# One tile's loop body in another order: five instruction lists and the PSUM turns that follow from them

## The chip, the cores and the metric

The program runs on 1 core of a Trainium2 chip. Its time is in device microseconds (us), the median of several executions. The kernel before took 1951.31 us, the median of 3 runs (1950.91 to 1955.12). The engines are PE (TensorE, the matmuls), PEld (its weight loads), DVE (VectorE), ACT (ScalarE), POOL (GpSimd) and SP (SyncE, which issues all DMAs).

## The reference

x is 64 sequences of 64 positions of 256 numbers. Three layers run one after the other:

```python
x = x + liquid_scan_block(cond_attention(x))
# cond_attention: layernorm, 16 heads of 64 with one shared key and value head, one null key,
#   bias, causal mask, softmax, Wo (1024x256), layernorm
# liquid_scan_block(c): rmsnorm(c) @ in_proj (256x1024) -> x_in, z;  a = sigmoid(silu(x_in) @ A_proj + b)
#   h[t] = a[t] * a_base * h[t-1] + B[t] * x[t];  y = sum_n h * C;  (y + D x) * silu(z) @ out_proj + c
x = x + experts(cond2_attention(x))
# cond2_attention: the same shape with l2-normed queries and keys and a bias from a small MLP
# experts: 8 experts, argmax gate, one-hot sum over all 8 (each 256x256), plus their bias
```

## The kernel before

Two sequences make one tile of 128 partitions, so there are 32 tiles. Each tile passes through three streams: **a** (first attention), **b** (scan) and **c** (second attention, gate and experts). Everything is float32; the products of b and of the experts are made of three float32r matmuls each, for high and low parts (`product`, L615 to L617).

The kernel is software-pipelined by hand. `ORDER` holds one list for each engine: `b.bc@2` in the list of PE means that in iteration i that engine runs step bc of stream b for tile i-2. `iterations` (in `build`) runs the lists: the first 6 iterations and the last 5 are unrolled, the rest is a hardware loop. Before given iterations stands set-up work: on DVE, ACT and PE all weight preparation of b and c stands ahead of iteration 2 (`setup_bc`; DVE has about 41 us of it), on POOL the folding of the bias of c (`fold_bias`, L1595 and L1599) stands ahead of iteration 3. Each engine is strictly in order, and steps wait for each other by semaphores that count results, so that a wait holds up all that stands behind it in the same list.

The 8 PSUM banks are shared by `TURNS`: each bank has a circular list of users, and `a.xt@0>act.xnT` means that the next user may write once ACT has done xnT of that tile. Ahead of each user PE waits for the end of the one before it (`banks.free`).

Steps that the text names, with their lines:

- PE: `xt` (a: L629, b: L726) transposes the normed input; `q0`, `q1` (L658) project queries; `S0`, `S1` (L680) are the scores; `qs` (L668) sums the squares of the queries with 8 products whose moving side is 2 columns wide; `PT0`, `PT1` (L693) transpose the probabilities; `O0`, `O1` (L704); `W` (L712) is the output projection; `kv` (L636, L641). Of b: `x`, `z` (L615 to L617 with w_in), `a` (the same with w_a, and L753), `bc` (the same with w_bc, 12 matmuls that are 32 columns wide), `gt` (L766, L767), `E0` to `E3` (L781), `G` (L772), `m0` to `m3` (L792), `yT` (L800), `out` (L807). Of c: `ct` (L822), `lg`, `oT` (L836), `ex0` to `ex3` (L615 to L617 with w_e), `eb` (L850).
- DVE: `c.S0`, `c.S1` (L1204) read the scores; `xn` (L1143) norms the input; `nh` (L1300, L1302) makes nl_hi and then nl_lo; `BC` (L1310) writes Bt and Ct from the bank of bc; `ac0` to `ac7` (L1387) add up the experts; `t0` to `t3` (L1332); `st2` (L1120 with bank) and `c` (L1250, L1254).
- POOL: `c.addb` (L1534), `addm` (L1543), `norm` (L1549), `c.qsq` (L1529), `dx` (L1567), `u0` to `u3` (L1574), `y0` to `y3` (L1582), `y` (L1588).

The wait that matters for the order of BC: gt waits for Ct, and E0 for nl_lo,

```python
def gt(t):
    pe.wait_ge(*banks.free("b.gt", t))
    pe.wait_ge(*dve.at("Ct", t))
```

and the wait inside nh: nl_lo starts when nl_hi is written.

```python
dve.tensor_copy(nl_parts[0][:, :], nl[:, :]).then_inc(d.done("nh"), 1)
dve.wait_ge(*d.at("nh", t))
dve.tensor_tensor(nl_parts[1][:, :], nl[:, :], nl_parts[0][:, :].bitcast(F32), ALU.subtract)
```

Of the kernel before, what the change touches and what calls it, by code (L numbers as in the profile page):

```python
# [102 lines left out]

ORDER = {
    "pe": """
        b.m3@3 c.eb@5 c.W@4 b.xt@2 a.q0@1 b.yT@3 c.ct@4 b.x@2 c.lg@4 b.out@3 b.z@2 c.oT@4 c.ex0@4
        a.q1@1 a.S0@1 b.xiT@2 c.xt@3 a.S1@1 c.kv@3 c.ex1@4 c.ks@3 c.q0@3 c.q1@3 b.a@2 b.bc@2 a.xt@0
        c.qs@3 c.S0@3 c.S1@3 c.ex2@4 a.PT0@1 a.PT1@1 b.gt@2 b.E0@2 b.E1@2 a.O0@1 a.O1@1 b.E2@2
        b.E3@2 b.G@2 a.W@1 b.m0@2 b.m1@2 c.ex3@4 a.kv@0 c.PT0@3 c.PT1@3 b.m2@2 c.O0@3 c.O1@3""",
    "act": """  # L110
        c.PT1@4 a.rstd2@2 c.O0@4 c.O1@4 b.rms@2 c.rstd2@4 b.xnT@2 c.cT@4 a.q0@1 b.yT@3 c.le@4 b.xe@2
        b.ze@2 b.xs@2 c.rstd@3 a.q1@1 c.xnT@3 b.zs@2 c.ksq@3 b.xiT@2 a.rstd@0 c.kr@3 c.q0@3 c.q1@3
        a.expm@1 a.prob@1 b.ae@2 b.nl@2 c.qr@3 a.xnT@0 c.oT@4 a.PT0@1 a.PT1@1 b.BT@2 b.E0@2 b.E0u@2
        a.O0@1 a.O1@1 c.expm@3 b.E1@2 b.E2@2 c.prob@3 b.E3@2 c.PT0@3""",
    "dve": """
        c.ac7@5 a.st2@2 b.t1@3 a.c@2 b.t2@3 b.t3@3 b.xn@2 c.out@5 c.st2@4 a.K@1 c.c@4 b.yl@2 c.cl@4
        c.lg@4 a.V@1 c.oh@4 a.st@0 b.x1@3 b.xg@2 b.zg@2 c.ac0@4 c.st@3 b.xi@2 c.mk@3 c.xn@3 c.ac1@4
        a.S0@1 a.S1@1 b.zi@2 c.kc@3 c.V@3 c.ks@3 b.xl@2 a.mx@1 a.mk@0 c.K@3 c.ac2@4 a.sub@1 a.xn@0
        c.ac3@4 a.den@1 b.ag@2 c.qs@3 b.nh@2 b.BC@2 c.S0@3 c.S1@3 c.ac4@4 b.CD@2 c.ac5@4 c.mx@3
        c.sub@3 b.Gm@2 c.den@3 b.t0@2 c.ac6@4""",  # L120
    "pool": """
        b.y0@3 b.y1@3 b.y2@3 b.y3@3 b.y@3 b.resid@2 b.dx@2 a.addm@1 c.qsq@3 a.norm@1 c.addb@3
        c.addm@3 b.u0@2 b.u1@2 c.norm@3 b.u2@2 b.u3@2""",
    "sp": """
        c.mask@4 b.xres@3 a.mask@1 a.x@1 c.store@5""",
}
# [1523 lines left out]
```

## Time and profile before

| | |
|---|---|
| median of 3 runs | 1951.31 us |
| the profiled execution | 1950.91 us |
| its span (first to last instruction) | 1949.1 us |
| PE busy | 1814.4 us, 93% |
| DVE busy | 1251.5 us, 64% |
| POOL busy | 883.7 us, 45% |
| ACT busy | 766.2 us, 39% |
| mean granted TensorE clock | 0.932 |

The page gives busy time per engine, then the span in 40 slices with the clock that TensorE was granted in each, then the chain of work that ended last. A time of an instruction is its start in us from the start of the span. Where instructions overlap in a pipeline, the difference of two starts tells more than the duration of one.

### The profile page before, as it was taken

The numbers are of one execution on the slowest core, as the hardware profiler recorded it, in microseconds if no ns is written. First come the engines' busy times: TensorE is split into PE (matmuls) and PEld (weight loads), VectorE is DVE, ScalarE is ACT, GpSimd is POOL, SyncE is SP. The second block draws the span as 40 slices with busy tenths as digits, with TensorE's granted clock in tenths as the row PEclk, the third lists the DMA queues.
The fourth block names the chain that finished last, engine by engine and source line by source line (L and its number), as shares of the span: only waits on it lengthen the run. The fifth ranks groups of instructions, "written<-read, shape, count | busy, mean of one in ns | idle before, by whom it ended". The sixth has DMA issues, their size and how long they took to land.

```text
span 1949.1 us, 37583 instructions
## 1 busy us (share of the span) xinstructions
PE 1814.4 (93%) x11407; PEld 1439.9 (74%) x11407; DVE 1251.5 (64%) x2747; ACT 766.2 (39%) x1783; POOL 883.7 (45%) x552
## 2 busy tenths in 40 slices
...
PEclk9698999999999999999999999999999999999877
...
DMA packets 40185, 26.52 MB, mean 14 GB/s; under 512 B 19786, under 2 KB 38226, under 8 KB 40148
## 3 DMA queue, kind: packets, MB, share of 16 engines
...
q8 instruction: 20, 0.33, 0.1%
q14 instruction: 17, 0.14, 0.0%
...
## 4 chain that ended last, share of the span: by engine, by line
PE 86%; DVE 7%; issue 3%; SPq 2%; POOL 1%; ACT 1%; DVEq 0%; DMA 0%; POOLq 0%
PE bank L712 12%; PE bank L658 9%; PE bank L615 8%; PE bank L680 7%; PE bank L617 7%; PE bank L616 7%; PE bank L704 6%; PE bank L792 6%; PE bank L668 3%; PE bank L693 3%; PE bank L807 3%; PE bank L781 3%; DVE c_xn L1143 2%; PE bank L641 2%; PE bank L636 2%
## 5 line engine op out<-in xcount | busy, mean ns | idle before, releaser
L1582 POOL TENSOR_TENSOR y<-y,u 128x512 f32<-128x512 f32 x128 | 163.1, 1274 | 39.8 <-DVE u L1332 32.3
L1562 POOL TENSOR_TENSOR resid<-xres,a_c 128x256 f32<-128x256 f32 x32 | 26.6, 833 | 292.8 <-DVE x L1340 251.5
L1529 POOL TENSOR_TENSOR c_prob<-c_qT 128x1024 f32<-128x1024 f32 x32 | 85.8, 2680 | 160.7 <-ACT c_qT L923 160.7
L1574 POOL TENSOR_TENSOR u<-xe,Ef 128x512 f32<-128x512 f32 x96 | 125.2, 1319 | 38.6 <-ACT Ef L1042 38.6
L615 PE MATMUL bank<-w_e_hi,cT_hi 128*128 128x512 f32 x256 | 132.7, 518 | 1.2 <-DVE c_c L1387 1.2
L792 PE MATMUL bank<-u,Gm 128*128 128x512 f32 x256 | 127.2, 600 | 3.7 <-DVE Gm L1324 3.7
L1534 POOL TENSOR_TENSOR c_prob<-c_prob,c_bias 128x1024 f32<-128x1024 f32 x32 | 76.7, 2396 | 117.6 <-DVE c_prob L1204 117.6
L658 PE MATMUL bank<-a_xnT,a_wq 128*128 128x128 f32 x1024 | 126.8, 278 | 0.0
L658 PEld LDWEIGHTS bank<-a_xnT,a_wq 128*128 128x128 f32 x1024 | 123.8, 195 | 2.7
L712 PE MATMUL bank<-c_wo,c_prob 128*128 128x256 f32 x512 | 120.7, 390 | 0.0
L1543 POOL TENSOR_TENSOR a_prob<-a_prob,a_mask 128x1024 f32<-128x1024 f32 x32 | 76.4, 2387 | 97.8 <-DVE a_prob L1200 97.8
L658 PE MATMUL bank<-c_xnT,c_wq 128*128 128x128 f32 x1024 | 119.7, 275 | 0.0
L712 PEld LDWEIGHTS bank<-a_wo,a_prob 128*128 128x128 f32 x512 | 97.2, 190 | 28.8 <-issue 14.6
L658 PEld LDWEIGHTS bank<-c_xnT,c_wq 128*128 128x128 f32 x1024 | 117.1, 192 | 0.0
L712 PE MATMUL bank<-a_wo,a_prob 128*128 128x256 f32 x512 | 115.8, 379 | 0.9 <-ACT a_prob L953 0.9
L712 PEld LDWEIGHTS bank<-c_wo,c_prob 128*128 128x128 f32 x512 | 95.9, 192 | 23.5 <-issue 10.6
L680 PE MATMUL bank<-c_K,c_qT 128*64 128x128 f32 x1024 | 112.5, 408 | 0.1
L1332 DVE TENSOR_TENSOR u<-bank,Ef 128x512 f32<-128x512 f32 x128 | 87.8, 687 | 37.1 <-PE bank L792 35.7
L616 PE MATMUL bank<-w_e_lo,cT_hi 128*128 128x512 f32 x256 | 106.9, 418 | 0.0
L1387 DVE SCALAR_TENSOR_TENSOR acc<-bank,oh,c_c 128x256 f32<-128x256 f32 x96 | 46.3, 483 | 93.8 <-PE bank L617 92.8
L617 PE MATMUL bank<-w_e_hi,cT_lo 128*128 128x512 f32 x256 | 106.0, 414 | 0.0
L946 ACT COPY c_qT<-bank 128x512 f32<-128x512 f32 x64 | 34.5, 589 | 179.5 <-PE bank L693 179.5
...
## 6 DMA issues: line engine op xcount, KB each, us to landing
...
```

Source lines behind the costliest of these rows:

```text
L615: pe.matmul(out, lhs[0][:, k, :], rhs[0], start=first, stop=False)
L616: pe.matmul(out, lhs[0][:, k, :], rhs[1], start=False, stop=False)
L617: return pe.matmul(out, lhs[1][:, k, :], rhs[0], start=False, stop=last)
L658: mm = pe.matmul(bank(f"q{half}")[:, m * P:(m + 1) * P], X.wq[:, k, hp * P:(hp + 1) * P], X.xnT[:, k, :], start=k == 0, stop=k == KD - 1)
L680: mm = pe.matmul(bank(f"S{half}")[b * S:(b + 1) * S, m * P:(m + 1) * P], X.qT[:, 4 * half + m, b * S:(b + 1) * S], X.K[:, b, :], start=Tru ...
L704: pe.matmul(bank(f"O{b}")[:, :], X.V[:, b, :], X.PT[:, :, b * S:(b + 1) * S], start=True, stop=True).then_inc(p.done(f"O{b}"), 1)
L712: mm = pe.matmul(bank("W")[:, 0:D], X.OT[:, hp, :], X.wo[:, hp, :], start=hp == 0, stop=hp == HP - 1)
L792: pe.matmul(banks[f"b.m{l}"][:, :], Gm[:, l, :], u[l][:, :], start=True, stop=True).then_inc(p.done(f"m{l}"), 1)
L1332: dve.tensor_tensor(tm[l][:, :], banks[f"b.m{l}"][:, :], Ef[l][:, :], ALU.mult)\
L1529: pool.tensor_tensor(qsq[:, :, :], X.qT[:, :, :], X.qT[:, :, :], ALU.mult)\
L1574: pool.tensor_tensor(u[l][:, :], xi[:, :], (E0u if l == 0 else Ef[l])[:, :], ALU.mult)\
L1582: pool.tensor_tensor(y[:, :], y[:, :], tm[l][:, :], ALU.add).then_inc(g.done(f"y{l}"), 1)
```

## The change

All five lists keep their steps; the lists of PE, ACT, DVE and POOL are written in another order, and `TURNS` with them. Nothing else in the file differs, and the list of SP is the same. `MAX_LAG` is 5 in both, from SP's `c.store@5`. A first look at the lists is misleading: the lags of many steps fall by one (c.eb@5 becomes c.eb@4), but those steps stand at the head of the list before and at its end after, which is the same place in the cycle. What moves against the rest on PE is: ex2 goes ahead of qs; bc goes from behind a to behind c.S1; ex3 goes from behind m1 to behind a.PT1, and a.xt behind it; a.kv goes ahead of a.W; O0 and O1 of a go ahead of E1; m0 follows W directly; yT goes from behind q0 to the end of the iteration, and out ahead of x.

```diff
 ORDER = {
     "pe": """
-        b.m3@3 c.eb@5 c.W@4 b.xt@2 a.q0@1 b.yT@3 c.ct@4 b.x@2 c.lg@4 b.out@3 b.z@2 c.oT@4 c.ex0@4
...
-        c.qs@3 c.S0@3 c.S1@3 c.ex2@4 a.PT0@1 a.PT1@1 b.gt@2 b.E0@2 b.E1@2 a.O0@1 a.O1@1 b.E2@2
...
+        c.xt@3 a.S1@1 c.kv@3 c.ex1@4 c.ks@3 c.q0@3 c.q1@3 b.a@2 c.ex2@4 c.qs@3 c.S0@3 c.S1@3
+        b.bc@2 a.PT0@1 a.PT1@1 c.ex3@4 a.xt@0 b.gt@2 b.E0@2 a.O0@1 a.O1@1 b.E1@2 b.E2@2 b.E3@2
...
+        c.S1@3 a.xn@0 b.nh@2 b.BC@2 c.ac5@4 c.ac6@4 b.CD@2 c.mx@3 c.sub@3 b.Gm@2 c.den@3 c.ac7@4
...
 TURNS = {
     0: """
-        c.ex0@4>dve.ac1 a.S1@1>dve.S1 c.ex1@4>dve.ac3 a.xt@0>act.xnT a.PT1@1>act.PT1 b.G@2>dve.Gm
-        a.kv@0>dve.V1""",
+        c.ks@3>dve.ks b.bc@2>dve.Ct a.xt@0>act.xnT a.kv@0>dve.V1 c.PT0@3>act.PT0 c.W@3>dve.cn""",
```

Bank 0 now goes from bc to a.xt, so that a.xt waits for Ct. (Line numbers of the changed kernel are 2 higher from L490 on.)

On PE, in the last unrolled iteration before the loop, behind step a of the scan (L753 is its last matmul). Before:

```order
L753 MATMUL bank<-decay_bias,bias_ones 128x512
L615 MATMUL bank<-w_bc_hi,xiT_hi 128x32
...
L629 MATMUL bank<-consts,a_xn 128x128 x2
L668 MATMUL bank<-consts,c_prob 128x2 x8
L680 MATMUL bank<-c_K,c_qT 64x128 x16
L615 MATMUL bank<-w_e_hi,cT_hi 128x512
...
L693 MATMUL bank<-consts,a_prob 128x128 x8
L766 MATMUL bank<-consts,Bt 128x128
```

And in the changed kernel:

```order
L755 MATMUL bank<-decay_bias,bias_ones 128x512
L617 MATMUL bank<-w_e_hi,cT_hi 128x512
...
L670 MATMUL bank<-consts,c_prob 128x2 x8
L682 MATMUL bank<-c_K,c_qT 64x128 x16
L617 MATMUL bank<-w_bc_hi,xiT_hi 128x32
...
L695 MATMUL bank<-consts,a_prob 128x128 x8
L617 MATMUL bank<-w_e_hi,cT_hi 128x512
...
L631 MATMUL bank<-consts,a_xn 128x128 x2
L768 MATMUL bank<-consts,Bt 128x128
```

The 32-column matmuls (bc) and a.xt stood between a and qs; now ex2 stands there, and bc comes after the scores.

On DVE, the same iteration, from the sum of a's softmax on. Before:

```order
L1285 TENSOR_SCALAR yT<-yT 128x512
L1190 TENSOR_SCALAR qss<-bank 128x16
L1300 CAST nl_hi<-yT 128x512
L1302 TENSOR_TENSOR nl_lo<-yT,nl_hi 128x512
L1310 TENSOR_TENSOR Bt<-bank,lam_b 128x4x16
L1310 TENSOR_TENSOR Ct<-bank,lam_c 128x4x16
L1204 TENSOR_TENSOR c_prob<-bank,qr 128x512 x2
L1387 SCALAR_TENSOR_TENSOR acc<-bank,oh,c_c 128x256
L1316 TENSOR_TENSOR CD<-bank,consts 128x512
```

And in the changed kernel:

```order
L1192 TENSOR_SCALAR qss<-bank 128x16
L1287 TENSOR_SCALAR yT<-yT 128x512
L1206 TENSOR_TENSOR c_prob<-bank,qr 128x512 x2
L1145 TENSOR_SCALAR a_xn<-a_xin,a_mv,a_rstd 128x256
L1302 CAST nl_hi<-yT 128x512
L1304 TENSOR_TENSOR nl_lo<-yT,nl_hi 128x512
L1312 TENSOR_TENSOR Bt<-bank,lam_b 128x4x16
L1312 TENSOR_TENSOR Ct<-bank,lam_c 128x4x16
L1389 SCALAR_TENSOR_TENSOR c_c<-bank,oh,acc 128x256
L1389 SCALAR_TENSOR_TENSOR acc<-bank,oh,c_c 128x256
```

nh and BC stood ahead of the reads of the scores (c_prob x2), and now stand behind them, with a_xn in front.

At the start, on DVE, where the set-up of b begins (w_in_hi). Before, it follows the softmax of tile 0 directly; in the changed kernel the keys, values and st2 of iteration 1 stand in front of it:

```order
L1236 RECIPROCAL a_rden<-a_den 128x16
L1220 TENSOR_SCALAR a_mask<-a_mask_u 128x64
L1145 TENSOR_SCALAR a_xn<-a_xin,a_mv,a_rstd 128x256
L1161 TENSOR_SCALAR a_K<-bank,nk_col 64x2x64 x2
L1173 TENSOR_TENSOR a_V<-bank,nv_row 64x2x64 x2
L1122 BN_STATS a_st<-bank 128x6
L1125 MEMSET wait_carrier 128x1
L1126 BN_AGGR a_mv<-a_st 128x2
L1412 TENSOR_SCALAR w_in_hi<-xe,norm_w 128x512
```

On POOL, the bias fold of c (c_bias) stood between u3 and y0 of tile 0; in the changed kernel it stands between y3 and y:

```order
L1576 TENSOR_TENSOR u<-xe,Ef 128x512 x3
L1584 TENSOR_TENSOR y<-y,u 128x512 x4
L1597 TENSOR_TENSOR c_bias<-c_bias,c_null_bias 128x1024
L1601 TENSOR_TENSOR c_bias<-c_bias,consts 128x1024
L1590 TENSOR_TENSOR y<-y,ze 128x512
```

## Rows read from the trace of the kernel before

**Rows 1.** The page: busy time by engine, granted clock in 40 slices.

```profile
PE 1814.4 (93%) x11407; PEld 1439.9 (74%) x11407; DVE 1251.5 (64%) x2747; ACT 766.2 (39%) x1783; POOL 883.7 (45%) x552
...
PEclk9698999999999999999999999999999999999877
```

**Rows 2.** Stretches: us, busy us of PE, PEld, DVE, ACT, POOL, PEclk, DMA share, GB/s.

```profile
283.00:1797.00 1514.00, 1497.77 (x9614) 1194.75 (x9613) 1027.97 (x2237) 638.42 (x1483) 740.34 (x459) 0.96 0.03 7
212.00:220.00 8.00, 8.00 (x73) 6.92 (x72) 6.96 (x13) 3.13 (x7) 4.23 (x2) 1.00 0.00 0
1055.00:1062.00 7.00, 7.00 (x49) 6.49 (x49) 4.02 (x11) 1.58 (x5) 2.19 (x2) 0.54 0.00 0
136.00:139.00 3.00, 0.23 (x3) 0.03 (x1) 0.46 (x3) 0.58 (x1) 2.84 (x3) 1.00 0.00 0
```

**Rows 3.** Timeline of PE, one tile: start, us, line, out<-in, count [idle before <-releaser].

```profile
1041.79 0.44 PE L629 MATMUL bank<-consts,c_xn 128*128 128x128 f32 x2 [0.57 <-DVE c_xn L1143]
...
1053.13 0.28 PE L615 MATMUL bank<-w_bc_hi,xiT_hi 128*128 128x32 f32 x1
...
1054.77 2.70 PE L668 MATMUL bank<-consts,c_prob 128*128 128x2 f32 x16
1057.40 3.68 PE L680 MATMUL bank<-c_K,c_qT 128*64 128x128 f32 x32
```

**Rows 4.** Timeline of PE, the same steps in tile 212 to 220 us.

```profile
215.77 1.84 PE L668 MATMUL bank<-consts,c_prob 128*128 128x2 f32 x16
217.54 1.97 PE L680 MATMUL bank<-c_K,c_qT 128*64 128x128 f32 x32
```

**Rows 5.** Timeline of PE in one tile, from the end of the scores on.

```profile
1004.66 0.50 PE L615 MATMUL bank<-w_e_hi,cT_hi 128*128 128x512 f32 x1
...
1006.15 1.03 PE L693 MATMUL bank<-consts,a_prob 128*128 128x128 f32 x8
```

**Rows 6.** Timeline of DVE around the scores of c.

```profile
1001.69 1.16 DVE L1300 CAST nl_hi<-yT 128x512 fp32r<-128x512 f32 x1
1002.89 0.69 DVE L1302 TENSOR_TENSOR nl_lo<-yT,nl_hi 128x512 fp32r<-128x512 f32 x1
...
1004.78 0.69 DVE L1204 TENSOR_TENSOR c_prob<-bank,qr 128x512 f32<-128x512 f32 x1 [0.33 <-PE bank L680]
```

**Rows 7.** Timeline of POOL around them.

```profile
1000.49 2.09 POOL L1549 TENSOR_TENSOR a_prob<-a_prob,a_rden 128x1024 f32<-128x1024 f32 x1 [2.34 <-DVE a_rden L1234]
1005.55 2.40 POOL L1534 TENSOR_TENSOR c_prob<-c_prob,c_bias 128x1024 f32<-128x1024 f32 x1 [2.98 <-DVE c_prob L1204]
1008.03 2.37 POOL L1543 TENSOR_TENSOR c_prob<-c_prob,c_mask 128x1024 f32<-128x1024 f32 x1
```

**Rows 8.** Timelines, DVE beside POOL: at 50 and 1022 us.

```profile
49.90 0.40 DVE L1410 TENSOR_SCALAR w_in_hi<-xe,norm_w 128x512 fp32r<-128x512 f32 x1
50.20 2.12 DVE L1410 TENSOR_SCALAR w_in_hi<-ze,norm_w 128x512 fp32r<-128x512 f32 x1
...
50.06 1.99 POOL L1549 TENSOR_TENSOR a_prob<-a_prob,a_rden 128x1024 f32<-128x1024 f32 x1 [5.64 <-DVE a_rden L1234]
...
1021.91 1.27 POOL L1582 TENSOR_TENSOR y<-y,u 128x512 f32<-128x512 f32 x1 [0.17 <-POOL y L1582]
...
1022.46 1.01 DVE L1254 TENSOR_TENSOR a_c<-a_c,a_g_out 128x256 f32<-128x256 f32 x1
```

**Rows 9.** Timelines of the start: DVE, POOL and PE.

```profile
90.95 0.43 DVE L1120 BATCH_NORM_STATS2 a_st<-bank 128x6 f32<-128x256 f32 x1
...
92.20 0.54 DVE L1250 TENSOR_SCALAR a_c<-bank,a_mv,a_rstd 128x256 f32<-128x256 f32 x1 [0.60 <-ACT a_rstd L893]
...
59.52 3.69 PE L712 MATMUL bank<-a_wo,a_prob 128*128 128x256 f32 x16 [0.87 <-ACT a_prob L953]
...
129.76 2.35 POOL L1599 TENSOR_TENSOR c_bias<-c_bias,consts 128x1024 f32<-128x1024 f32 x1
...
139.17 0.63 PE L800 MATMUL bank<-consts,y 128*128 128x128 f32 x4 [2.95 <-POOL y L1588]
```

More of the change, by code:

```diff
@@ L105 @@
     "pe": """
-        b.m3@3 c.eb@5 c.W@4 b.xt@2 a.q0@1 b.yT@3 c.ct@4 b.x@2 c.lg@4 b.out@3 b.z@2 c.oT@4 c.ex0@4
-        a.q1@1 a.S0@1 b.xiT@2 c.xt@3 a.S1@1 c.kv@3 c.ex1@4 c.ks@3 c.q0@3 c.q1@3 b.a@2 b.bc@2 a.xt@0
-        c.qs@3 c.S0@3 c.S1@3 c.ex2@4 a.PT0@1 a.PT1@1 b.gt@2 b.E0@2 b.E1@2 a.O0@1 a.O1@1 b.E2@2
-        b.E3@2 b.G@2 a.W@1 b.m0@2 b.m1@2 c.ex3@4 a.kv@0 c.PT0@3 c.PT1@3 b.m2@2 c.O0@3 c.O1@3""",
+        a.q0@1 b.xt@2 c.ct@4 b.out@3 c.lg@4 b.x@2 b.z@2 c.oT@4 c.ex0@4 a.q1@1 a.S0@1 b.xiT@2
@@ L110 @@
+        c.xt@3 a.S1@1 c.kv@3 c.ex1@4 c.ks@3 c.q0@3 c.q1@3 b.a@2 c.ex2@4 c.qs@3 c.S0@3 c.S1@3
+        b.bc@2 a.PT0@1 a.PT1@1 c.ex3@4 a.xt@0 b.gt@2 b.E0@2 a.O0@1 a.O1@1 b.E1@2 b.E2@2 b.E3@2
+        b.G@2 a.kv@0 a.W@1 b.m0@2 b.m1@2 c.PT0@3 c.PT1@3 b.m2@2 c.O0@3 c.O1@3 b.m3@2 c.eb@4
+        c.W@3 b.yT@2""",
     "act": """
-        c.PT1@4 a.rstd2@2 c.O0@4 c.O1@4 b.rms@2 c.rstd2@4 b.xnT@2 c.cT@4 a.q0@1 b.yT@3 c.le@4 b.xe@2
-        b.ze@2 b.xs@2 c.rstd@3 a.q1@1 c.xnT@3 b.zs@2 c.ksq@3 b.xiT@2 a.rstd@0 c.kr@3 c.q0@3 c.q1@3
@@ L113 @@
-        a.expm@1 a.prob@1 b.ae@2 b.nl@2 c.qr@3 a.xnT@0 c.oT@4 a.PT0@1 a.PT1@1 b.BT@2 b.E0@2 b.E0u@2
-        a.O0@1 a.O1@1 c.expm@3 b.E1@2 b.E2@2 c.prob@3 b.E3@2 c.PT0@3""",
+        b.rms@2 c.rstd2@4 b.yT@3 c.cT@4 b.xnT@2 a.q0@1 c.le@4 b.xe@2 b.ze@2 c.oT@4 b.xs@2
+        c.rstd@3 a.q1@1 c.xnT@3 b.zs@2 b.xiT@2 c.ksq@3 a.rstd@0 c.kr@3 c.q0@3 c.q1@3 a.expm@1
+        a.prob@1 b.ae@2 c.qr@3 b.nl@2 a.PT0@1 a.PT1@1 b.BT@2 a.xnT@0 b.E0@2 a.O0@1 b.E0u@2
+        a.O1@1 b.E1@2 c.expm@3 b.E2@2 b.E3@2 c.prob@3 c.PT0@3 c.PT1@3 c.O0@3 c.O1@3 a.rstd2@1""",
@@ L115 @@
     "dve": """
[L116 to L120, printed above, removed]
+        a.c@2 c.st2@4 b.xn@2 c.c@4 c.cl@4 b.yl@2 c.lg@4 b.x1@3 c.oh@4 b.xg@2 a.st@0 b.zg@2
```

27 lines of the change are left out of this document (16 added, 11 removed).

## The prediction

> **What bounds the kernel.** I read the page first [rows 1]: PE is busy for 93% of the span and no other engine is over 64%; it is full in every slice but those of the start and the end. Next I took one long stretch of whole tiles [rows 2]: from 283 to 1797 us, in which a.W starts anew 27 times, PE is busy for 1497.8 of 1514.0 us. So a tile takes 1514.0 / 27 = 56.07 us, of which PE idles 16.2 / 27 = 0.60. The timeline shows where: ahead of c.xt, which waits for c_xn (0.57) [rows 3]. The third view is the granted clock. It is 0.96 over that stretch, so some 4% of a tile's time, 2.2 to 2.3 us, is full-speed work that half-speed stretches cost. I looked for the place: at 1055 to 1062 us the clock is 0.54, PE being busy all through [rows 2]. It fell from 2.4 to 1.2 GHz just after bc (12 matmuls of 32 columns, 1053.13 on), a.xt and the start of qs (moving side 2 columns). At the low level qs takes 2.70 and the scores 3.68 us [rows 3]; in the one early tile in which the clock held, 1.84 and 1.97 (clock 1.00) [rows 2, 4]. The difference is 2.57 us. That is three numbers for a tile: 56.07 = 53.2 of work at full speed + 0.60 idle + 2.3 for the low clock.
>
> **The change in the loop.** No instruction comes or goes, so the 53.2 stay. Only waits and the clock can change.
>
> Removed: the low stretch. Ahead of qs now stands ex2 (six matmuls of 512 columns) and not bc and a.xt; the stretch with few columns is shorter by bc's 1.36 us (1054.77 - 1053.13, less some 0.28 for a.xt) [rows 3], and I expect the clock to hold through qs and the scores, as it did in the tile of 212 us [rows 4], whose qs and scores follow each other in the same way. That gives 2.3 us a tile. Removed too: the wait of c.xt. c_xn ran beside POOL's dx; in the new order dx stands behind c.addm. That gives 0.60.
>
> Added: a wait of a.xt, by bank 0, for Ct, and this is the largest term. In the old order BC was done ahead of the scores, and gt followed much later. Now bc comes behind c.S1, and on DVE BC stands behind c.S0, c.S1, a.xn, nl_hi and nl_lo. I count from the end of c.S1 on PE, once for each engine.
>
> PE reaches a.xt after bc (1.36), a.PT0 and PT1 (1.0) and ex3 (1.3 to 1.5 by ex2's 1.49, whose first matmul carries a start-up) [rows 5]: at 3.7 us.
>
> DVE reads the second scores from 0.1 to 0.8 (0.69) [rows 6]. The end of it starts addb on POOL after 0.08 (1005.47 to 1005.55, rows 6 and 7), and addm follows addb without a gap (1007.95 to 1008.03) [rows 7]. So for nearly 5 us POOL is in an instruction that reads SBUF, and DVE has three instructions queued there which read SBUF through it as well. What happens then the trace shows in three places.
> - A DVE instruction that started 0.16 us ahead of POOL's is not held (w_in_hi 0.40); the next one in DVE's list, issued 0.14 after POOL's start, is held until POOL's end and then 0.27 longer (50.20 + 2.12 = 52.32 against 52.05) [rows 8].
> - nl_hi beside norm: it ends at 1002.85, norm at 1002.58 [rows 6, 7]. So nl_hi is held too, and also ends 0.27 later.
> - A tensor_tensor with both inputs in SBUF is held as well: a_c, 1.01 us, ends 0.29 after POOL's y (1023.47 against 1023.18) [rows 8]. It has 256 columns; nl_lo has 512, so I give it 0.55.
>
> In the new order: a.xn starts just ahead of addb and passes (0.4). addb then takes its 2.40 and some 0.1 for having waited, until 3.4. nl_hi is held until then, ends at 3.65 and holds addm up a little. nl_lo needs nl_hi's semaphore; by then addm has been waiting for 0.2 us, so it goes first, and ends at 3.4 + 0.1 + 2.4 + 0.1 = 6.0. nl_lo ends at 6.55, Bt and Ct at 6.8. PE waits from 3.7 to 6.85: 3.1 us. E0's other waits (nl_lo, ac5 by bank 5) end by 7.2, when xt and gt are through, so they add nothing. The bounds: if POOL's addm loses against nl_lo, Ct is there at 4.8 and the wait is 1.1; if a.xn loses against addb as well, all three are held once more, behind dx (1.3): 4.3. I take 3.1, since the three places all show that whoever is issued later waits, and the gaps there (0.14 and 0.16) are those here.
>
> What the new idle time does to the clock has no row of its own. PE idle for 3 us at 136 to 139 us did not bring it down (1.00) [rows 2]; at the start and at the end, where PE waits for single steps (2.95 ahead of yT) [rows 9], the clock is low now and then (9698 and 9877) [rows 1]. Between nothing and a low stretch in each tile as long as today's (2.3) I take the middle, 1.15.
>
> Sum for a tile: + 3.1 + 1.15 - 2.3 - 0.6 = + 1.35 us. The rest of the chains has room: the scores' softmax on DVE ends later by the wait of CD, but PE comes to c.PT0 3 us later too and yT stands no earlier among PE's steps than y of POOL comes, since a.st2 and a.c moved behind t3 on DVE and hold up the u's no more. The new wait is in each iteration from 4 to 31: 28 x 1.35 = + 38 us.
>
> **The start.** DVE began the set-up of b at 49.90, in the shade of tile 0's transposes and a.W, which starts at 59.52 [rows 8, 9]. Now K, V and st2 stand in front, and st2 waits for a.W, which has kv ahead of it. W's start 59.52 and its 3.69 [rows 9], st2's 0.43, and 0.7 for kv (an estimate, by xt's 0.44 and the wait for its copy) make 64.3, so + 14.4. From that go st2 and its rstd, done by then (92.20 - 90.95 = 1.25) [rows 9], and 1.7 of w_in_hi, which no longer runs beside norm (2.12 against 0.40) [rows 8]. a_c comes 11.4 later; q0 of tile 1 now fills PE while it is made (an estimate of 1.4), and b.x starts 10 us later. Then POOL: the fold of c's bias held y0 until 132.1 (129.76 + 2.35) [rows 9]. Now y0 to y3 go first and the fold (4.3) delays y: y ends 2.8 later, and PE meets it with q0 and xt still to do, since yT is ahead of them: 5 us for the work behind. That is + 15; I take off 2, an estimate, for waits of the next tiles that this covers: + 13.
>
> **The end** has the same chain (c of tile 31) in both; ex2 now fills PE while qs waits and ex3 goes earlier. I take 0, within 4 either way.
>
> Sum: 1950.91 + 38 + 13 = 2002 us. The profiled execution is 0.4 us below the median, which changes nothing.
>
> **Rivals.**
> - *Held once only.* nl_lo gets in before addm. For it: POOL's start after DVE's release is a matter of 0.1 us. Against it: rows 8. The wait is then 1.1, too short for the clock to fall: 1.1 - 2.3 - 0.6 = - 1.8 a tile, - 50, + 13: 1914 us, faster. This one decides the sign; the point is a wait of a.xt of some 2.4 us a tile, where loop and start together cost as much as they give.
> - *The wait as forecast, and the clock holds in all tiles*, as at 136 to 139 us: 3.1 - 2.3 - 0.6 = + 0.2 a tile: 1970 us.
> - *The clock falls by idle time alone.* A mechanism of this kernel: if the fall at 1055 us has to do with short idle moments in PE's array that the busy row hides, and not with the narrow matmuls, then taking bc away does nothing for it, and a gap of 3.1 us adds a second fall: 3.1 - 0.6 + 1.15 = + 3.65 a tile, + 102 + 13: 2066 us. Against it: PE and PEld are full there (7.00 and 6.49 of 7.00) [rows 2], and the tile of rows 4 is the same work without a fall. The Trainium skill (TensorE: Matmul & The Clock Gate, HAM oscillation) lays re-throttling to idle gaps of PE between bursts of matmuls; by it nothing is gained ahead of qs and a new gap is the worst that a change can bring. The row at 1055 to 1062 us, low while PE was never idle, shows that here it is not the only cause.
>
> **Chances.** The forecast 0.68, its own range 1978 to 2026 (a wait of 2.7 to 3.5 with 0.5 to 1.8 for the clock, start 8 to 16). Held once: 0.17 (1890 to 1935). Clock holds: 0.10. Idle time alone: 0.05. The range 1940 to 2035 leaves out most of the second and fourth. Faster by over 0.2% (what a measurement can tell from no change): 0.18; within it 0.02; slower 0.80.
>
> **What would show it.** PE's row of a.xt (L631) or of its weight load with some 3 us of idle in each tile, laid to DVE Ct or Bt (L1312); nl_lo (L1304) at 2.5 to 3 us instead of 0.69, nl_hi (L1302) about as long; clock 1.00 through qs and the scores, c_K's group at near 280 ns a matmul instead of 408; c.xt without its wait; w_in_hi starting near 64 us; yT of tile 0 with the fold ahead. It is wrong if nl_lo stays at 0.7 or the clock still falls at qs.

## The result and the profile after

The changed kernel takes 2015.49 us (median of 4 runs, 2013.9 to 2020.76) and the kernel before 1951.46 us (4 runs, 1950.91 to 1955.12). The ratio is 1.0332 with a 95% interval of 1.0316 to 1.0349: 3.3% slower. The profiled execution took 2020.76 us, 5.3 above the median; its span is 2019.5 us, 70.4 more than before.

The page of the changed kernel (busy time by engine, then the clock in 40 slices) and its stretches (us; busy us of PE, PEld, DVE, ACT, POOL; granted clock; DMA share; GB/s), beside [rows 1, 2]:

```profile
PE 1784.0 (88%) x11407; PEld 1401.7 (69%) x11407; DVE 1371.0 (68%) x2747; ACT 766.1 (38%) x1783; POOL 890.6 (44%) x552
...
PEclk9687999999999999999999999999999999999987
```

```profile
283.00:1797.00 1514.00, 1420.52 (x9258) 1121.92 (x9257) 1090.97 (x2158) 615.09 (x1431) 717.67 (x443) 0.97 0.03 7
1045.00:1055.00 10.00, 10.00 (x84) 8.54 (x82) 9.57 (x15) 3.21 (x7) 4.54 (x2) 1.00 0.00 0
1059.00:1066.00 7.00, 4.30 (x11) 2.21 (x11) 6.59 (x9) 2.31 (x5) 3.60 (x3) 0.77 0.00 0
```

PE is busy 30 us less and idle far more: 93.5 of 1514.0 us in the middle stretch, or 3.6 a tile, against 0.60. DVE is busy 119.5 us more with the same 2747 instructions, 3.7 us a tile. Those are not new work: the counts are the same, and single instructions take longer than before, as the rows below show. One tile on PE (start, us, line, out<-in, count, idle before) shows where PE's idle time is, and what became of the clock:

```profile
1050.63 1.84 PE L670 MATMUL bank<-consts,c_prob 128*128 128x2 f32 x16
1052.40 1.97 PE L682 MATMUL bank<-c_K,c_qT 128*64 128x128 f32 x32
...
1061.69 0.44 PE L631 MATMUL bank<-consts,a_xn 128*128 128x128 f32 x2 [3.55 <-DVE Ct L1312]
...
1062.72 3.57 PE L706 MATMUL bank<-a_qT,a_V 128*128 128x512 f32 x4
```

qs and the scores run at the high level now (1.84 and 1.97 us, against 2.70 and 3.68 in [rows 3]). But a.xt waits 3.55 us for Ct, and behind that wait the clock is low: O0 and O1 take 3.57 us here (2.4 to 3.6 over the tiles), where at the high level the same four matmuls take 1.88. The wait of c.xt is gone. DVE and POOL in that tile say why Ct is late:

```profile
1052.83 1.73 DVE L1287 TENSOR_SCALAR yT<-yT 128x512 f32<-128x512 f32 x1
1054.48 1.28 DVE L1206 TENSOR_TENSOR c_prob<-bank,qr 128x512 f32<-128x512 f32 x2
1055.68 0.40 DVE L1145 TENSOR_SCALAR a_xn<-a_xin,a_mv,a_rstd 128x256 f32<-128x256 f32 x1
1056.00 2.63 DVE L1302 CAST nl_hi<-yT 128x512 fp32r<-128x512 f32 x1
1058.66 2.71 DVE L1304 TENSOR_TENSOR nl_lo<-yT,nl_hi 128x512 fp32r<-128x512 f32 x1
...
1061.43 0.21 DVE L1312 TENSOR_TENSOR Ct<-bank,lam_c 128x64 f32<-128x64 f32 x1
...
1052.38 1.90 POOL L1551 TENSOR_TENSOR a_prob<-a_prob,a_rden 128x1024 f32<-128x1024 f32 x1 [2.92 <-DVE a_mask L1220]
1055.84 2.51 POOL L1536 TENSOR_TENSOR c_prob<-c_prob,c_bias 128x1024 f32<-128x1024 f32 x1 [1.56 <-DVE c_prob L1206]
1058.42 2.40 POOL L1545 TENSOR_TENSOR c_prob<-c_prob,c_mask 128x1024 f32<-128x1024 f32 x1
```

Read it as a relay. a_xn starts 0.16 us ahead of addb (1055.84) and passes in 0.40. nl_hi, issued 0.16 behind it, is held to 1058.63, addb's end (1058.35) and 0.28 more. By then addm has been waiting and runs first; nl_lo ends at 1061.37, 0.55 behind addm's end. This part of the pattern, down to the 0.55, is the one that the prediction worked out. What it did not have is the first line: yT (step ag), which stood directly behind the sum of a's softmax and now stands behind the mask, ac4 and qss, is issued 0.45 us after norm has started, is held too, and makes the reads of the scores late.

Taking the same point of the program in both traces gives the parts of the 70.4 us. c's scores of tile 0 start 14.66 us later than before, those of tile 1 18.98, of tile 28 77.33 later (1731.17 and 1808.50), and the span ends 70.4 later. How much of it is the start cannot be read there, since the loop's loss begins at once; the first experiment separates them.

### The profile page after: what moved, and what is told of

Its sections match the earlier page's. It is cut to its first block, busy times and chain, and to the rows that moved or that the text cites. A ratio compares the mean times of both kernels' runs of the same rounds, so it can differ in the third digit from the quotient of the medians.

```text
span 2019.5 us, 37635 instructions
## 1 busy us (share of the span) xinstructions
PE 1784.0 (88%) x11407; PEld 1401.7 (69%) x11407; DVE 1371.0 (68%) x2747; ACT 766.1 (38%) x1783; POOL 890.6 (44%) x552
## 4 chain that ended last, share of the span: by engine, by line
PE 71%; DVE 15%; issue 9%; POOL 2%; SPq 2%; DVEq 1%; ACT 1%; DMA 0%; POOLq 0%; ACTq 0%
PE bank L714 11%; PE bank L660 9%; PE bank L706 7%; PE bank L794 6%; PE bank L617 5%; PE bank L619 4%; PE bank L618 4%; PE bank L682 4%; DVE nl_hi L1302 4%; PE bank L783 3%; PE bank L809 3%; PE bank L643 2%; PE bank L638 2%; PE bank L695 2%; SPq L448 2%
## 5 line engine op out<-in xcount | busy, mean ns | idle before, releaser
L631 PE MATMUL bank<-consts,a_xn 128*128 128x128 f32 x64 | 20.3, 417 | 128.5 <-DVE Ct L1312 101.2
L617 PE MATMUL bank<-w_e_hi,cT_hi 128*128 128x512 f32 x256 | 114.5, 447 | 0.7 <-ACT c_qT L925 0.7
L631 PEld LDWEIGHTS bank<-consts,a_xn 128*128 128x128 f32 x64 | 8.8, 191 | 141.3 <-DVE Ct L1312 114.0
L1551 POOL TENSOR_TENSOR a_prob<-a_prob,a_rden 128x1024 f32<-128x1024 f32 x32 | 61.4, 1919 | 98.1 <-DVE a_mask L1220 95.4
```

The costliest lines, as they stand in the source:

```text
L617: pe.matmul(out, lhs[0][:, k, :], rhs[0], start=first, stop=False)
```

## The experiments

All of them change only the lists, but for the second. The kernel before was timed again beside each of them, with medians from 1950.85 to 1952.30 us. The lines of the diffs are shown in part.

**The wait itself: nh ahead of the scores' reads.**

```diff
-        c.qs@3 b.ag@2 c.S0@3 c.S1@3 a.xn@0 b.nh@2 b.BC@2
+        c.qs@3 b.ag@2 b.nh@2 c.S0@3 c.S1@3 a.xn@0 b.BC@2
```

> The changed kernel with one step of DVE's list moved: nh (nl_hi, nl_lo) ahead of the reads of the scores, BC left behind them. Theory (POOL holds): nl_hi and nl_lo take 2.63 and 2.71 us only because POOL's addb and addm run; ahead of the scores they take 0.46 and 0.69, the reads of the scores come 1.2 us later, Bt and Ct are done about 1.3 us behind them, and the wait of a.xt (3.55) falls under 0.5. The idle time gone, the low-clock stretch behind it (1.7 us a tile) goes too. 53.3 to 54.5 us a tile, since POOL's softmax chain, 1.2 later, may make c.PT0 wait by up to 1: 1880 to 1910 us. Rival 1 (the list is simply too long, whoever holds it): only nh's own 1.15 us leaves the path, 2.4 stay: 1975 to 1985. Rival 2 (the wait goes, the clock falls all the same, by the narrow matmuls): near 1930.

Measured: 1960.72 us, ratio 1.0054 (1.0037 to 1.0071). nl_hi takes 0.43 us and nl_lo 0.69, the wait of a.xt is gone and the clock is 1.00 over the middle stretch:

```profile
283.00:1797.00 1514.00, 1449.02 (x9611) 1137.61 (x9610) 1073.17 (x2238) 644.15 (x1483) 752.57 (x459) 1.00 0.03 7
```

So the hold of nl and the low clock behind the wait both go when nh stands ahead of the reads. But the tile is 56.1 us, not 54, since three other waits took the place. The timelines of PE, DVE and POOL in one tile of this run show them, and where they come from:

```profile
1023.01 0.50 PE L617 MATMUL bank<-w_e_hi,cT_hi 128*128 128x512 f32 x1 [0.40 <-DVE c_prob L1206]
1032.15 3.72 PE L714 MATMUL bank<-a_wo,a_prob 128*128 128x256 f32 x16 [1.56 <-ACT Ef L1044]
1038.31 1.09 PE L695 MATMUL bank<-consts,c_prob 128*128 128x128 f32 x8 [0.43 <-POOL c_prob L1551]
...
1028.62 1.22 DVE L1213 TENSOR_REDUCE c_mx<-c_prob 128x16 f32<-128x1024 f32 x1 [2.33 <-POOL c_prob L1545]
1029.87 1.20 DVE L1215 TENSOR_SCALAR c_mx<-c_mx 128x16 f32<-128x16 f32 x1
1031.11 2.24 DVE L1225 TENSOR_TENSOR c_prob<-c_prob,c_mx 128x1024 f32<-128x1024 f32 x1
...
1029.78 1.26 POOL L1576 TENSOR_TENSOR u<-xe,u 128x512 f32<-128x512 f32 x1
1031.01 3.48 POOL L1576 TENSOR_TENSOR u<-xe,Ef 128x512 f32<-128x512 f32 x2
```

The reads of the scores come 1.2 us later, addb and addm with them, and so c's softmax; ACT meets c.expm ahead of E2 in its list, and a.W waits for E2's bank. The softmax is late for a second reason too, and it is the old one: c_mx, issued 0.09 us behind POOL's u, takes 1.20 us instead of 0.17, and the subtraction behind it 2.24 instead of 1.22. In the changed kernel both ran free. c.expm needs c_mx, so about 1.0 of the 1.56 us of a.W is that hold (an estimate, 1.20 less 0.17). The time is 50 us above the theory's range, 14 below rival 1's and 30 above rival 2's. The run has a second use: its tile is as long as before's, so its distance to the kernel before stays flat, between 16.2 and 17.6 us from tile 2 to tile 28 and most often near 16.9. That is what the start costs: 16.9 us. The loop then costs 77.3 - 16.9 = 60.4 us, 2.2 for each tile, and the end gives back 77.3 - 70.4 = 6.9.

**POOL as the holder.** The same order, but addb and addm of c work on one head of 16, so the bias and the mask of the other 15 are left out:

```diff
-                    pool.tensor_tensor(X.prob[:, :, :], X.prob[:, :, :], X.bias[:, :, :], ALU.add)\
+                    pool.tensor_tensor(X.prob[:, 0:1, :], X.prob[:, 0:1, :], X.bias[:, 0:1, :], ALU.add)\
```

(and addm in the same way for c).

> The changed kernel with its order as it is, but POOL's addb and addm of c work on 1 of the 16 heads (bias and mask are left out for the other 15), so they take 0.2 us each. Theory (POOL holds): nl_hi 0.46, nl_lo 0.69, no wait of a.xt above 0.3, no low-clock stretch: 53.3 us a tile, 1870 to 1890 us. Rival 1 (DVE's list is too long or something else holds nl): nl_hi and nl_lo stay near 2.6, the time stays within 2000 to 2016.

Measured: 1863.74 us, ratio 0.9560 (0.9544 to 0.9576). The middle stretch, and the groups of DVE in it (count, then busy us and mean ns of one, then idle before):

```profile
283.00:1797.00 1514.00, 1503.51 (x10018) 1196.21 (x10016) 1079.98 (x2339) 665.40 (x1548) 696.90 (x489) 1.00 0.03 8
```

```profile
L1304 DVE TENSOR_TENSOR nl_lo<-yT,nl_hi 128x512 fp32r<-128x512 f32 x29 | 20.1, 693 | 1.0
L1302 DVE CAST nl_hi<-yT 128x512 fp32r<-128x512 f32 x29 | 15.4, 533 | 0.0
```

Not one list was altered, and 152 us went with two steps of POOL (6 us more than the range had): PE idles 10.5 us in 1514, the clock is 1.00, and the tile is 53.0 us. So PE's own work at the high level is 52.6 us and its waits are 0.4 (the prediction had 53.2 of work), and the changed order is a good one for PE; DVE and POOL together are what it cannot carry. The run shortens c's softmax as well, so it is the fall of nl_hi and nl_lo to 533 and 693 ns that speaks for the hold, and not the whole of the 152 us.

**One part of the change alone.** In the kernel before, only nh and BC of DVE go behind the reads of the scores:

```diff
-        c.qs@3 b.nh@2 b.BC@2 c.S0@3 c.S1@3 c.ac4@4
+        c.qs@3 c.S0@3 c.S1@3 b.nh@2 b.BC@2 c.ac4@4
```

> The kernel before with one part of the change alone: on DVE nh and BC stand behind the reads of the scores (PE, ACT, POOL, the banks, a_xn and dx as before). Theory (a DVE instruction in flight when POOL starts passes, the next is held to POOL's end): nl_hi is issued as c.S1's read ends, 0.1 ahead of addb, and takes some 0.46; nl_lo is held by addb, 2.3 to 2.7 us; Bt and Ct follow it, 3.9 us behind the end of the scores on PE, which comes to gt after ex2 and the transposes (2.5): a wait of gt of 1.4 us a tile, the low clock at qs as before: 57.4 us a tile, 1985 to 1995 us. Rival (both nl are held, as in the changed kernel): the wait of gt is near 4, 2060. Rival (the order of nh against the scores alone costs nothing, it needs bank 0): 1951.

Measured: 1980.23 us, ratio 1.0139 (1.0117 to 1.0162). DVE and POOL in one tile of this run, and the group of gt on PE in the middle stretch:

```profile
1028.37 0.42 DVE L1300 CAST nl_hi<-yT 128x512 fp32r<-128x512 f32 x1
1028.82 2.74 DVE L1302 TENSOR_TENSOR nl_lo<-yT,nl_hi 128x512 fp32r<-128x512 f32 x1
...
1028.53 2.48 POOL L1534 TENSOR_TENSOR c_prob<-c_prob,c_bias 128x1024 f32<-128x1024 f32 x1 [1.36 <-DVE c_prob L1204]
```

```profile
L766 PE MATMUL bank<-consts,Bt 128*128 128x128 f32 x27 | 8.8, 327 | 36.4 <-DVE Ct L1310 36.4
```

Here nl_hi is the one that starts 0.16 us ahead of addb and passes, and nl_lo is held, over addb to its end (1031.01) and 0.55 more. The wait of gt is 36.4 / 27 = 1.35 us a tile, where 1.4 was expected, and bank 0 has no part in it. The time is still 5 us under the expected range: the tile is 56.9 us and not 57.4, since the clock was low in 18 of its 27 tiles only, where in the kernel before it is low in 27 of 28 (0.97 over the stretch against 0.96); why it holds in the others this run does not tell. With a_xn between the read and nh, as in the changed kernel, a_xn is the one that passes and both nl are held, one by addb and one by addm.

**Bt and Ct first.** The changed kernel with BC ahead of nh:

```diff
-        c.S1@3 a.xn@0 b.nh@2 b.BC@2
+        c.S1@3 a.xn@0 b.BC@2 b.nh@2
```

> The changed kernel with BC ahead of nh on DVE. Theory: Bt and Ct, small and from a bank, are done 0.5 us behind a_xn, a.xt and gt no longer wait, but nl_lo comes when it did, so the wait moves to E0: 3.55 less the 0.7 of a.xt and gt, 2.8 us a tile, with the low-clock stretch behind it: 0.7 us a tile less, 1995 us (1988 to 2000). Rival (bank 0's turn is what costs): the wait goes: 1880 to 1900.

Measured: 2017.16 us, ratio 1.0335 (1.0316 to 1.0353), no different from the changed kernel and 17 us above the expected range. The wait moved as expected, from a.xt to E0, but it is longer than I had it, 3.3 us against 2.8 (DVE and PE):

```profile
998.92 2.71 DVE L1304 TENSOR_TENSOR nl_lo<-yT,nl_hi 128x512 fp32r<-128x512 f32 x1
...
1002.16 0.79 PE L783 MATMUL bank<-nl_hi,sums 128*128 128x512 f32 x1 [3.29 <-DVE c_c L1389]
```

nl_lo ends at 1001.63, and E0 starts 0.5 later: its bank 5 had ac5 before it, which stands behind nl_lo on DVE. So Bt and Ct, small and read from a bank, are only the messengers. The wait is nl's, and bank 0's turn is not what costs: with a.xt free of it, PE stands still almost as long at E0. Two things cancel in the total: c's scores of tile 0 come 3.9 us later than in the changed kernel, and the tiles from there to tile 28 lose 7.3 us less (from tile 5 on 58.03 us each, against 58.21).

**The term that was short: yT.** yT directly behind the sum of a's softmax, ahead of the mask:

```diff
-        a.den@1 a.mk@0 c.ac4@4 c.qs@3 b.ag@2 c.S0@3
+        a.den@1 b.ag@2 a.mk@0 c.ac4@4 c.qs@3 c.S0@3
```

> The changed kernel with yT of b (step ag) on DVE directly behind the softmax sum of a, ahead of the mask, ac4 and qss. In the changed kernel yT is issued 0.45 us after POOL's norm has started and takes 1.73 us instead of 0.43 (1052.83), so that c.S0's read starts at 1054.48 and c.S1's read ends 1.46 us behind PE's last score, where 0.8 was forecast. Theory: yT passes in 0.43, the reads end 0.66 earlier, addb, addm and nl_lo with them, the wait of a.xt falls from 3.55 to 2.9: 1990 to 2000 us. Rival 1 (another instruction of DVE is held in yT's place, the reads come as late): 2010 to 2016. Rival 2 (the wait falls, but the low-clock stretch grows by it, since the tile keeps a length of 58.03): 2010 to 2016 with a wait of 2.9.

Measured: 2064.31 us, ratio 1.0588 (1.0570 to 1.0605), slower than the changed kernel by 49. What rival 1 names is what happened, but its 2010 to 2016 is as far off as the theory's time (DVE, POOL and PE in one tile):

```profile
1013.84 0.37 DVE L1287 TENSOR_SCALAR yT<-yT 128x512 f32<-128x512 f32 x1
1014.12 1.89 DVE L1220 TENSOR_SCALAR a_mask<-a_mask_u 128x64 f32<-128x64 uint8 x1
1015.93 0.47 DVE L1389 SCALAR_TENSOR_TENSOR acc<-bank,oh,c_c 128x256 f32<-128x256 f32 x1
...
1017.09 1.29 DVE L1206 TENSOR_TENSOR c_prob<-bank,qr 128x512 f32<-128x512 f32 x2 [0.61 <-ACT qr L934]
...
1014.00 1.97 POOL L1551 TENSOR_TENSOR a_prob<-a_prob,a_rden 128x1024 f32<-128x1024 f32 x1 [2.92 <-DVE a_rden L1236]
...
1024.29 0.69 PE L631 MATMUL bank<-consts,a_xn 128*128 128x128 f32 x2 [4.52 <-DVE Ct L1312]
```

yT passes in 0.37, and the mask is held in its place: an instruction that takes 0.13 us by itself takes 1.89. Now qss stands behind a held instruction, where in the changed kernel it ran ahead of it, and with it ACT's qr and the reads of the scores. The wait of a.xt grows to 4.52 in this tile, and the tiles are 59.2 and 60.3 us in turn. Rival 2 fell with it: the wait did not shrink. So how long the wait was, over the 3.1 of the prediction, does hang on who is held by norm, but no run shows what freeing yT alone would give.

**The start, DVE's part.** K, V, t0 to t3, st2 and out of DVE and rstd2 of ACT at the head of the next iteration. The cycle is the same; only the set-up now stands ahead of K, V and st2 of iteration 1:

```diff
+        a.K@1 a.V@1 b.t0@3 b.t1@3 b.t2@3 b.t3@3 a.st2@2 c.out@5
         a.c@2 c.st2@4 b.xn@2 c.c@4 c.cl@4 b.yl@2 c.lg@4 b.x1@3 c.oh@4 b.xg@2 a.st@0 b.zg@2
...
-        a.K@0 a.V@0 b.t0@2 b.t1@2 b.t2@2 b.t3@2 a.st2@1 c.out@4""",
```

> The changed kernel with the cycle as it is, but DVE's K, V, t0 to t3, st2, out and ACT's rstd2 written at the head of the next iteration, so that the set-up of b and c stands ahead of K, V and st2 of iteration 1 again. Theory: w_in_hi starts near 50 us and not near 64; the start costs 10 to 13 us less: 2002 to 2006 us, the tile as before at 58.0. Rival (the start's loss comes from POOL's bias fold and from PE's order): less than 4 us: 2012 to 2016.

Measured: 2010.15 us, ratio 1.0302 (1.0283 to 1.0321). w_in_hi starts near 50 us again, and c's scores of tile 0 come 6.41 us behind before's instead of 14.66: 8.3 us of the start, where 10 to 13 was expected. It stays 8.1 to 8.5 us ahead of the changed kernel up to tile 24 and loses 3 of them behind it, where it has a second tile of 59.7 us, with a low stretch twice as long as in the others, and longer tiles after that; the total fell by 5.3, to 4 above the expected range.

**The start, both parts.** POOL's y0 to y3 at the head of the next iteration as well, so the bias fold is ahead of them:

```diff
-        b.y@3 b.resid@2
+        b.y0@3 b.y1@3 b.y2@3 b.y3@3 b.y@3 b.resid@2
...
-        c.norm@3 b.u3@2 b.y0@2 b.y1@2 b.y2@2 b.y3@2""",
+        c.norm@3 b.u3@2""",
```

> As the run with DVE's and ACT's steps at the head of the next iteration (2010.2), and with POOL's y0 to y3 at the head of the next iteration too, so that the fold of c's bias stands between u3 and y0 of tile 0 again. Theory: the fold ahead of y0 delayed y of tile 0 less than the fold between y3 and y: 3 us less, 2007. Rival: the fold is hidden either way, yT now being the last step of the iteration: 2010 (within 1.5).

Measured: 2004.85 us, ratio 1.0270 (1.0252 to 1.0289). c's scores of tile 0 stand 3.41 us behind before's, 3.0 less than in the run above, as expected. Both parts together give back 11.3 us at that point and 10.6 in the total. The rest of the start no run takes apart.

**The low clock, in the kernel before.** One step of PE moved, ex2 from behind the scores to between a.xt and qs:

```diff
-        b.bc@2 a.xt@0 c.qs@3 c.S0@3 c.S1@3 c.ex2@4 a.PT0@1
+        b.bc@2 a.xt@0 c.ex2@4 c.qs@3 c.S0@3 c.S1@3 a.PT0@1
```

> The kernel before with one step of PE's list moved: ex2 (six matmuls of 512 columns) from behind c.S1 to between a.xt and c.qs; nothing else. It asks whether the clock falls there because bc, a.xt, qs stand together. Theory (the narrow stretch brings the clock down): the clock holds in qs and the scores in most tiles, 2.2 us a tile: 1885 to 1900 us. Rival (the clock falls for another reason, some idle or the sum of the tile's work): the low stretch stays, somewhere in the tile: 1945 to 1955.

Measured: 1916.71 us, ratio 0.9830 (0.9814 to 0.9847). Its middle stretch, and qs and a.PT0 on PE:

```profile
283.00:1797.00 1514.00, 1460.23 (x9714) 1156.39 (x9713) 1039.35 (x2278) 653.26 (x1510) 753.53 (x470) 1.00 0.03 8
```

```profile
1041.87 1.84 PE L668 MATMUL bank<-consts,c_prob 128*128 128x2 f32 x16
1046.78 1.09 PE L693 MATMUL bank<-consts,a_prob 128*128 128x128 f32 x8 [1.18 <-DVE c_prob L1204]
```

The clock is 1.00 over all of it: bc, a.xt and qs, all narrow, no longer stand together, and the low stretch is gone from every tile. The tile is 55.0 us. It falls short of the 1885 to 1900 because ex2 had also covered c.S1's read, whose bank a.PT0 uses: 1.18 us of new wait in each tile. The clock holds although PE idles more than before (53.8 us in 27.5 tiles, 1.95 each, against 0.60), so the idle time that the busy row shows is not the cause of that low stretch. Whether it is the few columns or short idle moments between such matmuls, which the row would hide, the run does not separate; both go when the narrow ones are parted.

**Three versions that try for the rest.** The first adds to this last one gt, E0 and E1 ahead of a.PT0 (with ACT's BT and E0 ahead of its PT0), and dx behind c.norm on POOL:

```diff
-        c.qs@3 c.S0@3 c.S1@3 a.PT0@1 a.PT1@1 b.gt@2 b.E0@2 b.E1@2 a.O0@1
+        c.qs@3 c.S0@3 c.S1@3 b.gt@2 b.E0@2 b.E1@2 a.PT0@1 a.PT1@1 a.O0@1
...
-        b.dx@2 a.addm@1 c.qsq@3 a.norm@1 c.addb@3 c.addm@3 b.u0@2 b.u1@2 c.norm@3 b.u2@2 b.u3@2
+        a.addm@1 c.qsq@3 a.norm@1 c.addb@3 c.addm@3 b.u0@2 b.u1@2 c.norm@3 b.dx@2 b.u2@2 b.u3@2
```

> The kernel before with three moves that the runs so far point to: ex2 between a.xt and qs (the clock holds: 1916.7, with 1.18 us of wait ahead of a.PT0 and 0.58 ahead of c.xt left in each tile of 55.0); gt, E0 and E1 ahead of a.PT0 (ACT's BT and E0 likewise), which puts 1.1 us of ready work into the wait for c.S1's read; on POOL dx behind c.norm instead of ahead of a's addm, so that c_xn is not held. Theory: 55.0 - 1.1 - 0.6 = 53.3 us a tile, and 1917 - 29 x 1.65 = 1869 us (1865 to 1885). Rival (the later dx and the later transposes of a turn into waits of a.W and of c's norm): 1895 to 1915.

Measured: 1913.40 us, ratio 0.9802 (0.9783 to 0.9821). The rival was right. The two waits of the version above are gone and two others stand in their place (PE):

```profile
1006.89 1.12 PE L792 MATMUL bank<-u,Gm 128*128 128x512 f32 x2 [0.72 <-POOL u L1574]
1048.53 1.99 PE L704 MATMUL bank<-a_qT,a_V 128*128 128x512 f32 x4 [0.73 <-ACT a_qT L946]
```

The second splits the cover:

```diff
-        b.gt@2 b.E0@2 b.E1@2 a.PT0@1 a.PT1@1 a.O0@1 a.O1@1 b.E2@2
+        b.gt@2 b.E0@2 a.PT0@1 a.PT1@1 b.E1@2 b.E2@2 a.O0@1 a.O1@1
...
-        b.u0@2 b.u1@2 c.norm@3 b.dx@2
+        b.u0@2 b.dx@2 b.u1@2 c.norm@3
```

> The kernel before with ex2 between a.xt and qs, as in the run of 1916.7, but the cover put in two places: gt and E0 ahead of a.PT0 (0.7 us), E1 and E2 between a.PT1 and a.O0 (0.9 us), and on POOL dx behind u0, in its gap of 1.3 us. The last attempt (1913.4) lost 0.73 ahead of a.O0, since nothing stood between the transposes and it, and 0.76 ahead of m2 by the dx behind the norm. Theory: waits of 0.5 ahead of a.PT0 and none else: 53.7 us a tile, 1880 us (1874 to 1890). Rival (a new wait again, of m0 or m1 for u by dx): 1895 to 1915.

Measured: 1903.51 us, ratio 0.9774 (0.9738 to 0.9810), the fastest of the kernels that do all the work, 2.3% faster than before. That is in the rival's range and 14 us above the theory's, though the new wait is not the one that the rival named. The tile is 54.6 us (DVE, POOL and PE):

```profile
1046.11 1.20 DVE L1213 TENSOR_SCALAR c_mx<-c_mx 128x16 f32<-128x16 f32 x1
...
1044.78 1.27 POOL L1574 TENSOR_TENSOR u<-xe,u 128x512 f32<-128x512 f32 x1
1046.01 1.27 POOL L1567 TENSOR_TENSOR y<-xe,d_row 128x512 f32<-128x512 f32 x1
...
1049.30 2.13 PE L792 MATMUL bank<-u,Gm 128*128 128x512 f32 x4 [0.52 <-DVE Gm L1324]
```

The new wait is of m0 for Gm (0.52), and its root is of the same kind again: c_mx, 16 columns wide and 0.17 us by itself, is held for 1.20 by POOL's dx, which I had put into POOL's gap as free. With it c's subtraction and Gm are a microsecond late.

The third mends the changed kernel: nh ahead of the reads, the start as in the run of 2004.85, ACT's c.expm behind E2 and E3, dx behind c.norm:

```diff
-        a.O1@1 b.E1@2 c.expm@3 b.E2@2 b.E3@2 c.prob@3
+        a.O1@1 b.E1@2 b.E2@2 b.E3@2 c.expm@3 c.prob@3
...
-        c.addb@3 c.addm@3 b.dx@2 b.u0@2 b.u1@2 b.u2@2 c.norm@3 b.u3@2
+        c.addb@3 c.addm@3 b.u0@2 b.u1@2 b.u2@2 c.norm@3 b.dx@2 b.u3@2
```

> The changed kernel with all that the runs point to: nh ahead of the scores' reads (1960.7), the set-up and the fold at their old places (10.6 us at the start), ACT's expm of c behind E2 and E3 (it kept Ef from a.W: 1.56 us a tile), dx behind c's norm on POOL (it held c_mx and the subtraction). Theory: 56.1 - 1.6 = 54.5 us a tile less what dx held: 1900 us (1885 to 1910). Rival (the softmax of c, 1.2 us later since nh went ahead, bounds the tile, and its wait only moves from a.W to c.PT0): 1940 to 1950.

Measured: 1980.98 us, ratio 1.0153 (1.0135 to 1.0171), 71 us above the theory's range, 31 above the rival's, and worse than nh's move alone (1960.72), though it starts earlier. The wait left a.W and came back at m1 (DVE and PE in one tile), whose bank waits for ac7, which stands behind c's softmax on DVE:

```profile
1033.46 2.25 DVE L1225 TENSOR_TENSOR c_prob<-c_prob,c_mx 128x1024 f32<-128x1024 f32 x1
...
1039.12 1.12 PE L794 MATMUL bank<-u,Gm 128*128 128x512 f32 x2 [1.55 <-DVE c_c L1389]
```

The subtraction takes 2.25 us instead of 1.22, beside POOL's u1 and u2, with dx gone from there. That is what it took in the run of 1960.72 with dx in place (2.24). So moving dx freed nothing: the next u stands where dx stood, and c_mx is held as before (1.21 us). That c's softmax bounds this order, the rival's point, is what the run shows, and 2 us of that softmax are the two holds (an estimate, 1.21 + 2.25 less 0.17 + 1.22), more than the 1.55 of m1. Why its tile is longer than 56.1 (56.2 to 57.6) stays open but for the clock, which is low for a short stretch in 10 of 27 tiles and in none in the run of 1960.72.

## Why the prediction came out as it did

The sign, the main mechanism and the range were right: 2015.5 against 2002, in 1940 to 2035 and in the narrower 1978 to 2026. The forecast was 13.5 us short of the median, 19 short of the profiled execution: it had a loss of 51 us, and 64 were measured. Point by point:

- **The clock at qs** (- 2.3 a tile): right. qs and the scores take 1.84 and 1.97. The run with ex2 moved shows the cause by itself: the low stretch goes with the narrow matmuls parted.
- **c.xt** (- 0.6): right; its wait is gone.
- **Who is held behind the scores**: right. a_xn passes (0.40), nl_hi and nl_lo are held once each (means of 2.63 and 2.71 over 26 tiles), Bt and Ct come at once. The run with short POOL instructions and the run with DVE's part alone show it as the cause. The Trainium skill (SBUF — State Buffer, Who interferes with whom) has it that issue order, not the shape of the instruction, decides which of the two blocks; the trace agrees, with 0.16 us ahead making 0.40 and 0.16 behind making 2.63.
- **The size of the wait** (+ 3.1): measured 91.6 us in 26 tiles, 3.5. The step that failed is "DVE reads the second scores from 0.1 to 0.8": the reads end at 1055.76, 1.4 behind PE's last score, since yT was held by norm before them (1.73 instead of 0.43). The order shows how it came about (qss ahead of yT now, with the mask and ac4), and [rows 6, 7] show norm running at that place, ahead of the scores. That yT's 1.3 us are the whole of the difference is read from this tile; the run that freed yT held another instruction instead, so no run shows it. The prediction looked for held instructions behind the scores and not ahead of them.
- **The clock behind the new wait** (+ 1.15, the middle of 0 and 2.3): measured 58.2 - 53.0 - 3.6 = 1.6, good to some tenths only, since PE's busy time for the same work is 52.6 us a tile in the run with short POOL steps and 53.7 in the run of 1960.72. Of the bounds the upper was nearer. The rival that the clock holds beside such a gap fell: it did at 136 to 139 us, and here it does not, tile after tile. In the run of 1960.72 a gap of 1.56 in each tile left the clock at 1.00; in the changed kernel one of 3.5 brought it down in each of 26 tiles. The length of the gap is not all of it: in the run of 1980.98 a low stretch follows the gap of 1.55 at m1 in some tiles and not in others.
- **The loop's sum**: + 1.35 forecast, + 2.2 measured, from these two terms; 60 us instead of 38. (The narrower range is not what its own bounds give: they make 1967 to 2034.)
- **The start** (+ 13): 16.9. Its sum of + 15, before 2 were taken off, was near what c's scores of tile 0 show (14.66), but by two errors that cancel. The set-up began at 62.6, not 64.3, and DVE's part was smaller than forecast (8.3, where b.x was to start 10 later); the fold's part was right (2.8 forecast, 3.0 measured). PE's wait for y was longer: the prediction let PE meet y with 5 us to wait, and it waits 8.55 against the 2.95 of [rows 9]. The 2 us taken off for what the next tiles cover had the wrong sign: the run of 1960.72 is 14.4 behind at tile 0 and about 16.9 from tile 3 on. The changed kernel at the start (DVE, POOL and PE):

```profile
61.92 0.43 DVE L1122 BATCH_NORM_STATS2 a_st<-bank 128x6 f32<-128x256 f32 x1 [2.27 <-PE bank L714]
...
62.59 0.46 DVE L1412 TENSOR_SCALAR w_in_hi<-xe,norm_w 128x512 fp32r<-128x512 f32 x1
...
148.59 2.34 POOL L1601 TENSOR_TENSOR c_bias<-c_bias,consts 128x1024 f32<-128x1024 f32 x1
151.01 1.26 POOL L1590 TENSOR_TENSOR y<-y,ze 128x512 f32<-128x512 f32 x1
...
152.42 1.08 PE L802 MATMUL bank<-consts,y 128*128 128x128 f32 x4 [8.55 <-POOL y L1590]
```

- **The end** (0, within 4): - 6.9, outside its bounds. From c's scores of tile 29 to the end PE is busy 112.4 us at a clock of 0.87, against 125.6 at 0.79 before (11.8 us shorter, after 4.9 more were lost from tile 28 to 29), while its idle time there is about the same (38.9 and 37.6). That points to the clock, which the step had not looked at; no run tests it.

The rival that held once only (1914) was wrong, the one by idle time alone (2066) was wrong too: its first half, that nothing would be gained at qs, fell, while its second, that a gap of 3 us brings a fall, is what happens. Two things that precede a low stretch are in these traces: narrow work without idle time, and a gap of 3.3 to 3.5 us.
